# One routing stage reordered: chunk 2's routing ahead of chunk 3's statistics, in an attention and expert kernel

### What is the reference?

```python
def reference(x, ...):
    x = x + layernorm(attention(layernorm(x)))      # 2 x 1024 tokens, width 512, 16 heads, causal, alibi
    x = x + layernorm(ffn(layernorm(x)))
    return x

def ffn(x, gate_w, w1, w2, w3, sw1, sw2, sw3, expert_bias):
    xt = x.reshape(2048, 512)
    scores = sigmoid(xt @ gate_w.T)                             # 8 experts
    _, sel = top_k(scores + expert_bias, 2)
    top_scores = take_along_axis(scores, sel, axis=1)
    order = argsort(sel.reshape(-1), stable=True)               # rows sorted by expert
    routed_in = xt[order // 2] * top_scores.reshape(-1)[order][:, None]
    routed_out = grouped_swiglu(routed_in, w1, w2, w3, counts)  # bf16, hidden 352
    shared = silu(xt @ sw1.T) * (xt @ sw3.T) @ sw2.T            # fp32
    return shared.at[order // 2].add(routed_out)
```

### What does the change do?

In the last part of the plan chunk 2's logits, choice of experts and rank are done before the statistics of chunk 3's second layernorm; TensorE takes rank 2 ahead of the third shared unit of chunk 2. The scaling of chunk 2's eight row tiles on ScalarE is cut into pieces of three, one, two and two tiles ("rows"), put between other units; three more row tiles get buffers of their own in place of the ring. Chunk 3's residual addition is split, two tiles on VectorE and two on GpSimd, and the high and low parts of chunk 3's transposed input are made by halves. TensorE does the first product of shared unit 0 of chunk 3 ("half") before rank 3, and the second product behind it, with the count after that. Three low parts of chunk 2 move to other places. The work done is the same.

```diff
@@ -254,23 +254,27 @@
         ("norm", 2, 3), ("norm", 2, 4), ("root", 2, 1), ("xs", 0, 1), ("route", 1), ("hid", 1, 1),
         ("norm", 2, 5), ("hid", 1, 2), ("proj", 3, 0), ("rank", 1), ("pos", 1), ("tr", 2, 0),
         ("tr", 2, 1), ("hilo", 2), ("xs", 1, 0), ("proj", 3, 1), ("gate", 2), ("norm", 3, 0),
-        ("root", 3, 0), ("norm", 3, 1), ("hid", 2, 0), ("logits", 2), ("x1", 3), ("norm", 3, 3),
-        ("norm", 3, 4), ("xs", 1, 1), ("root", 3, 1), ("norm", 3, 5), ("hid", 2, 1), ("route", 2),
-        ("hid", 2, 2), ("tr", 3, 0), ("tr", 3, 1), ("high", 2, 2), ("rank", 2), ("pos", 2),
-        ("xs", 2, 0), ("hilo", 3), ("gate", 3), ("xs", 2, 1), ("logits", 3), ("low", 2, 2),
-        ("route", 3), ("pos", 3), ("xs", 3, 0), ("xs", 3, 1), ("table",), ("hid", 3, 0), ("high", 3, 0),
+        ("root", 3, 0), ("norm", 3, 1), ("x1", 3),
+        ("hid", 2, 0), ("logits", 2), ("high", 2, 0), ("pool low", 2, 0), ("xs", 1, 1), ("route", 2),
+        ("rows", 2, 0, 0, 3), ("norm", 3, 3), ("norm", 3, 4), ("root", 3, 1), ("norm", 3, 5),
+        ("hid", 2, 1), ("pos", 2), ("hid", 2, 2), ("high", 2, 1), ("rows", 2, 0, 3, 4), ("xs", 2, 0),
+        ("tr", 3, 0), ("tr", 3, 1), ("rows", 2, 1, 0, 2), ("hilo", 3), ("gate", 3), ("logits", 3),
+        ("high", 2, 2), ("rows", 2, 1, 2, 4), ("xs", 2, 1), ("route", 3), ("pos", 3), ("low", 2, 1),
+        ("low", 2, 2), ("xs", 3, 0), ("xs", 3, 1), ("table",), ("hid", 3, 0), ("high", 3, 0),
         ("low", 3, 0), ("hid", 3, 1), ("high", 3, 1), ("low", 3, 1), ("hid", 3, 2),
         ("high", 3, 2), ("low", 3, 2), ("experts",)]
-PE_FROM = ("hid", 2, 2)
-PE_LAST = [("hid", 2, 2), ("tr", 3, 0), ("tr", 3, 1), ("rank", 2), ("gate", 3), ("logits", 3),
-           ("rank", 3), ("count",), ("hid", 3, 0), ("hid", 3, 1), ("hid", 3, 2)]
+PE_FROM = ("hid", 2, 0)
+PE_LAST = [("hid", 2, 0), ("logits", 2), ("hid", 2, 1), ("rank", 2), ("hid", 2, 2), ("tr", 3, 0),
+           ("tr", 3, 1), ("gate", 3), ("logits", 3), ("half", 3, 0), ("rank", 3), ("hid", 3, 0),
+           ("count",), ("hid", 3, 1), ("hid", 3, 2)]
 PE_PLAN = PLAN[:PLAN.index(PE_FROM)] + PE_LAST + PLAN[-1:]
-LATE = [u[1:] for u in PLAN if u[0] == "low"]
+LATE = [u[1:] for u in PLAN if u[0] in ("low", "pool low")]
 SEATED = [u for u in PE_PLAN if u[0] in ("tr", "proj", "gate", "logits", "hid", "rank", "count")]
 ROOTS = [(0, 0), (0, 1)] + [u[1:] for u in PLAN if u[0] == "root"]
 SEATS = 4
 RING = 4
-LATE_ROWS = (20, 21, 22, 23, 28, 29, 30, 31)
+LATE_ROWS = (16, 17, 18, 20, 21, 22, 23, 28, 29, 30, 31)
+ROWS_IN_FIRST = 7
 G_PARTS = ((slice(0, P), slice(0, MT - 1)), (slice(0, MROWS[-1]), slice(MT - 1, MT)))
 
 
@@ -489,9 +493,10 @@
             sil = place(a, "sil", [P, 4, TS], F32)
             gin_lo.append(place(a, f"gin_lo{CHUNKS - 2}", [P, MT, CH], F32R))
 
-        late_rows = [y_c[1][:, :, :].rearrange("p t d -> p (t d)")[:, n * WIDE // 2:(n + 1) * WIDE // 2]
-                     for n in range(len(LATE_ROWS) - 1)]
-        late_rows.append(y_c[2][:, 0:2, :].rearrange("p t d -> p (t d)")[:, 0:WIDE // 2])
+        late_rows = []
+        for n in range(len(LATE_ROWS)):
+            y, at = y_c[1 + n // ROWS_IN_FIRST], n % ROWS_IN_FIRST * WIDE // 2
+            late_rows.append(y[:, :, :].rearrange("p t d -> p (t d)")[:, at:at + WIDE // 2])
 
         def rows_at(n):
             if n in LATE_ROWS:
@@ -596,6 +601,7 @@
         c_std = sem("c_std")
         c_y1 = sem("c_y1")
         c_x1 = sem("c_x1")
+        c_x1_pool = sem("c_x1_pool")
         x1_stored = sem("x1_stored")
         c_xn = sem("c_xn")
         c_xhi = sem("c_xhi")
@@ -845,6 +851,8 @@
 
             def residual_out(n):
                 sp.wait_ge(c_x1, n + 1)
+                if n == CHUNKS - 1:
+                    sp.wait_ge(c_x1_pool, 1)
                 sp.dma_start(x1_d[n], x_c[:, :, :]).then_inc(x1_stored, 16)
 
             def residual_in(n):
@@ -1076,7 +1084,14 @@
                             out_offset=bass.IndirectOffsetOnAxis(place_c[:, c, k, t:t + 1], 0),
                             in_=rows_at(n), in_offset=None
                             ).then_inc(xs_late if n in LATE_ROWS else xs_out[n % RING], 16)
-                elif u[0] == "hid" and u[1:] not in LATE:
+                elif u == ("x1", CHUNKS - 1):
+                    c = CHUNKS - 1
+                    wait_alone(pool, c_x, 16 * (c + 1))
+                    wait_alone(pool, c_y1, c + 1)
+                    for t in range(2, TT):
+                        last = pool.tensor_tensor(x_c[:, t, :], y_c[c % 3][:, t, :], x_c[:, t, :], ALU.add)
+                    last.then_inc(c_x1_pool, 1)
+                elif u[0] == "pool low" or u[0] == "hid" and u[1:] not in LATE:
                     _, c, m = u
                     r = MROWS[m]
                     wait_alone(pool, c_ghi, c * MT + m + 1)
@@ -1231,13 +1246,15 @@
                     act.wait_ge(g_out, 16 * 4 * c)
                 act.copy(g_hi[0:r, m, :], g_c[0:r, m, :]).then_inc(c_ghi, 1)
 
-            def act_rows(c, k):
+            def act_rows(c, k, first=0, end=TT):
                 act.wait_ge(c_weight, c + 1)
                 act.wait_ge(c_xn, c + 1)
-                for t in range(TT):
+                for t in range(first, end):
                     n = 2 * TT * c + TT * k + t
                     if n >= RING and n not in LATE_ROWS:
                         act.wait_ge(xs_out[n % RING], 16 * ring_use(n))
+                    if n in (LATE_ROWS[0], LATE_ROWS[ROWS_IN_FIRST]):
+                        act.wait_ge(c_xs, n)
                     act.copy(rows_at(n)[:, D:].bitcast(I32),
                              sent_c[:, n:n + 1].to_broadcast([P, (WIDE - D) // 2]))
                     act.activation(rows_at(n)[:, 0:D], y_c[c % 3][:, t, :], ACT.Copy,
@@ -1308,9 +1325,9 @@
                     act.wait_ge(c_use, used(u))
                     act.copy(logT_c[:, :], ps[:, bank(u), :]).then_inc(c_free[slot(u)], 1)
                 elif u[0] == "logits":
+                    act.wait_ge(c_use, used(u))
                     if u[1]:
                         act.wait_ge(c_weight, u[1])
-                    act.wait_ge(c_use, used(u))
                     act.activation(sc_c[:, 0, :, :],
                                    ps[:, bank(u), 0:TT * E].rearrange("p (t e) -> p t e", e=E),
                                    ACT.Sigmoid).then_inc(c_free[slot(u)], 1)
@@ -1320,7 +1337,7 @@
                     act_hidden(*u[1:])
                 elif u[0] == "high":
                     high_hidden(*u[1:])
-                elif u[0] == "xs":
+                elif u[0] == "rows" or u[0] == "xs" and u[1] != 2:
                     act_rows(*u[1:])
                 elif u[0] == "experts":
                     act_experts()
@@ -1539,12 +1556,14 @@
                 elif n == 2:
                     dve.wait_ge(c_x, 16 * (c + 1))
                     dve.wait_ge(c_y1, c + 1)
-                    for t in range(TT):
+                    for t in range(TT if c < CHUNKS - 1 else 2):
                         last = dve.tensor_tensor(x_c[:, t, :], y[:, t, :], x_c[:, t, :], ALU.add)
                     last.then_inc(c_x1, 1)
                 elif n == 3:
                     wait_alone(dve, c_x1, c + 1)
                     for t in range(TT):
+                        if t == 2 and c == CHUNKS - 1:
+                            dve.wait_ge(c_x1_pool, 1)
                         last = dve.bn_stats(st_c[:, t, :], x_c[:, t, :])
                     cc.post(last)
                 else:
@@ -1684,14 +1703,18 @@
                 dve.tensor_tensor(g_lo[0:r, m, :], g_c[0:r, m, :], g_hi[0:r, m, :],
                                   ALU.subtract).then_inc(c_glo, 1)
 
-            def last_high():
+            def last_hilo():
                 c = CHUNKS - 1
+                dve.wait_ge(c_use, used(("hid", c - 1, MT - 1)))
                 for h in range(2):
                     v = ("tr", c, h)
                     dve.wait_ge(c_free[slot(v)], freed(v))
-                dve.wait_ge(c_use, used(("hid", c - 1, MT - 1)))
-                for d in range(DC):
-                    dve.tensor_copy(xT_hi[:, d, :], xT[:, d, :]).then_inc(c_xhi, 1)
+                    for d in range(2 * h, 2 * h + 2):
+                        dve.tensor_copy(xT_hi[:, d, :], xT[:, d, :]).then_inc(c_xhi, 1)
+                    for d in range(2 * h, 2 * h + 2):
+                        dve.wait_ge(c_xhi, DC * c + d + 1)
+                        dve.tensor_tensor(xT_lo[:, d, :], xT[:, d, :], xT_hi[:, d, :], ALU.subtract
+                                          ).then_inc(c_xlo, 1)
 
             def dve_experts():
                 dve.wait_ge(unused_done, 1)
@@ -1764,7 +1787,8 @@
                     norm(u[1], 2)
                 elif u[0] == "hilo":
                     if u[1] == CHUNKS - 1:
-                        last_high()
+                        last_hilo()
+                        continue
                     for d in range(DC):
```

(36 more changed lines are left out.)

### Where does the old version spend its time?

One profiled execution on the slowest core, in us unless ns is written; L12 is line 12 of the kernel. 1 busy time (PEld: TensorE's weight loads), 2 busy tenths in 40 slices (PEclk: granted clock), 3 DMA queues, 4 the chain that ended last, 5 costly groups with the idle time before them and its releaser, 6 DMA issues. The chain is left out here.

```text
span 798.9 us, 14133 instructions
## 1 busy us (share of the span) xinstructions
PE 744.3 (93%) x4450; PEld 475.6 (60%) x4450; DVE 471.5 (59%) x1169; ACT 382.6 (48%) x748; POOL 344.7 (43%) x439
## 2 busy tenths in 40 slices
PE   4999999979999999999999999899999599999996
PEld 3888887745445555545445443356656467777774
DVE  5635447765666666666666512749687734554376
ACT  4222222125666565666656654643567744444321
POOL 5700041383564757576655511204354533454432
PEclk9999999979999999999999999999999799999998
DMA  8854678670526698988987142262554338999386
GB/s 283 261 206 179 209 251 268 206 176 11 109 64 139 107 171 148 170 144 168 265 154 142 44 149 84 56 195 106 206 183 151 137 96 188 226 222 234 98 253 240
DMA packets 114533, 133.81 MB, mean 167 GB/s; under 512 B 58400, under 2 KB 75680, under 8 KB 113952
## 3 DMA queue, kind: packets, MB, share of 16 engines
q1 hardware_dynamic: 95664, 104.67, 48.3%
q0 software_dynamic: 16688, 21.84, 12.8%
q10 hardware_dynamic: 2112, 6.42, 2.6%
HBM read 84.59 MB, written 50.87 MB: 170 GB/s over the span
## 5 line engine op out<-in xcount | busy, mean ns | idle before, releaser
L1389 DVE CUSTOM_DVE_ANT_0 ps<-ps,alibi 128x1024 f32<-128x1024 f32 (+7 forms) x256 | 191.7, 777 | 108.8 <-PE ps L1809 80.7
L1170 ACT ACTIVATE probs<-ps,key_bias 128x512 f32<-128x512 f32 (+3 forms) x384 | 193.6, 584 | 124.4 <-PE ps L1900 112.1
L986 POOL TENSOR_SCALAR alibi<-rel_b,slp 128x256 f32<-128x256 f32 x128 | 117.1, 925 | 137.2 <-DVE xn_a L1363 69.3
L1926 PE MATMUL ps<-probs,ones 128*32 128x512 f32 (+3 forms) x768 | 145.6, 499 | 0.0
L1926 PE MATMUL ps<-probs,v_st 128*32 128x512 f32 (+3 forms) x672 | 126.2, 496 | 0.2 <-ACT raw L1190 0.2
L1809 PE MATMUL ps<-k_st,q_st 96*128 96x512 f32 (+3 forms) x288 | 96.0, 388 | 10.5 <-DVE rowmax L1389 9.3
L1809 PEld LDWEIGHTS ps<-k_st,q_st 96*128 96x128 f32 x288 | 47.7, 188 | 66.4 <-DVE rowmax L1389 48.6
L1010 POOL TENSOR_SCALAR_AFFINE_SELECT probs<-probs 128x256 f32<-128x256 f32 x112 | 45.3, 408 | 86.5 <-ACT probs L1170 84.3
L1900 PE MATMUL ps<-q_st,k_st 98*128 98x512 f32 (+3 forms) x288 | 78.3, 361 | 4.5 <-ACT probs L1170 3.8
L1092 POOL DMA_INDIRECT results_by_token<-ro,sent_t x46 | 45.8, 995 | 60.0 <-ACT ro L1285 32.9
L1926 PEld LDWEIGHTS ps<-probs,v_st 128*32 128x32 f32 x672 | 33.7, 109 | 58.7 <-issue 37.4
(11 more groups left out here) (194 smaller groups left out, 1313.2 us busy)
## 6 DMA issues: line engine op xcount, KB each, us to landing
qk_split<-qk_out SPq DMA_DIRECT2D x32, 512.0 KB, 4.2
q_st<-qk_split SPq DMA_DIRECT2D x36, 256.0 KB, 4.3
k_st<-qk_split SPq DMA_DIRECT2D x36, 256.0 KB, 6.5
w13r<-in_w POOLq DMA_DIRECT2D x16, 352.0 KB, 5.9
v_rows<-v_out SPq DMA_DIRECT2D x16, 256.0 KB, 2.2
attended<-raw SPq DMA_DIRECT2D x16, 256.0 KB, 3.3
att_c<-attended SPq DMA_DIRECT2D x4, 1024.0 KB, 7.6
rec_c<-one_over_sums SPq DMA_DIRECT2D x32, 128.0 KB, 4.9
```

The costliest lines, as they stand in the source:

```text
L986: pool.tensor_scalar(alibi[h % 2][:, cols], rel_b[:, cols], slp[:, it % GROUPS, h:h + 1], None, ALU.mult).then_inc(b_alibi, 1)
L1170: act.activation(probs[:, v % 4, e, 0:width], ps[:, score_bank(v, e), 0:width], ACT.Exp, bias=key_bias[it % 2][:, 2 * pair + e, j - 4 * qc ...
L1389: dve.tensor_tensor_reduce(scores, scores, alibi[h % 2][:, S - width:S], 1.0, -3e38, ALU.add, ALU.max, rowmax[:, h, i:i + 1]).then_inc(b_m ...
L1926: last = pe.matmul(ps[row:row + HD, VALUE_BANK, q0 - CH * qc:CH], lhsT, probs[:, v % 4, e, 0:width], start=j == 0, stop=j == 4 * qc + 3, t ...
```

### What were the times without the change?

| what | value |
| --- | --- |
| time, median of 3 runs | 801.09 us (798.94 to 801.63) |
| the profiled execution's own time; its span | 800.69 us; 798.9 us |
| TensorE (PE) busy, of the span | 744.3 us, 93% |
| VectorE (DVE), ScalarE (ACT), GpSimd (POOL) busy | 471.5, 382.6, 344.7 us |
| PE on the chain that ended last | 37% of the span; experts' lines L2047 8% and L2023 4% |
| 600 to 620 us: PE busy; granted clock | 19.59 of 20.00 us; 1.00 |
| 620 to 640 us: PE busy; granted clock | 10.78 of 20.00 us; 0.75 |
| 640 to 660 us: PE busy; granted clock | 18.64 of 20.00 us; 1.00 |
| 660 to 700 us: PE busy; share of the DMA engines | 40.00 of 40.00 us; 0.97 |

### Did it help?

Run time stayed within half a per cent, down by 0.47%.

The changed kernel took 797.42 us (794.55 to 801.06) against 800.82 us (797.48 to 804.66), 21 runs each: a ratio of 0.9953, 95% interval 0.9938 to 0.9969, by which it is 3.8 us faster. In a second comparison it took 795.34 us (4 runs) against 802.62 us (21 runs): 0.9901, interval 0.9885 to 0.9918. It is faster in both; how far is less certain than either interval says. One execution of all those told of here, in the experiment with the train held back, took 1199.58 us at a granted clock of 0.56 and is left out of its numbers.

The account below looks back on a forecast made before the run. TensorE, busy nearly all the time elsewhere, was taken to bound the kernel by its gap before the experts: 8.1 us of waits, less 1, plus 2, less 1, some 8 us; about 5.5 reach the end: 795.6 us, between 791.5 and 800.0.

Parts of the forecast that it names:

- the read-back's landing: Chunk 3's scattered rows ahead of the experts: read-back at about 646 us, an estimated 4 us to land, experts start near 650.
- Scaling out of the way of the sigmoid: ScalarE in chunk 3's gate stage: most of chunk 2's row scaling moves to earlier gaps, sigmoid near 629 us instead of 633.
- The end does not take all that TensorE gives: Experts' start: shared units end some 8 us earlier, experts six earlier because they need chunk 3's rows; about 5.5 reach the end.
- TensorE's 8.1 us of waits: TensorE behind chunk 3's last transposes: 2.6 us for the logits and 5.5 us for the ranks, less 1 that stays.
- The low clock in unit 0: Chunk 3's first shared unit on TensorE: the lower clock behind the wait for the ranks costs about 2 us, to be regained.
- The later layernorm: Chunk 3's layernorm now stands behind route 2, which costs its transposes about 1 us.
- The half of a shared unit in front of the ranks: TensorE's wait for chunk 3's ranks: filled by 12 matmuls 0.23 us apart, about 2.8 us.
- The strongest way to the other side: Route 2 and split rows delay chunk 3's square root and transposes 5 us or more, GpSimd slows VectorE: about 804 us; slower 0.09.

### Why was the prediction right, and what it didn't see?

The forecast was 795.6 us and faster, 5.5 us less than before; the two comparisons gave 797.42 us (ratio 0.9953, or 3.8 us less) and 795.34 us (0.9901, or 7.9 us less). The events of the traces bear the sum out: it put chunk 3's sigmoid 4 us earlier, the read-back's landing at 4 us and the experts 5.5 to 6 us earlier, and they came 4.2 us earlier, 4.07 us and 5.2 to 6.1 us earlier.

**The main cause.** The kernel is faster because the routed experts start 5.2 to 6.1 us earlier, counted from VectorE's cast that writes the places of chunk 1 (58.76 and 59.33 us before, 53.27 and 53.55 us changed), and everything behind takes the same 142.6 to 143.1 us. Two things had to come forward for this. The rows that the experts read come 3.8 us earlier: the read-back is issued 49.2 us behind that cast instead of 53.0. And TensorE's three shared units of chunk 3 end 7.6 us earlier (VectorE's last product of them starts at 49.96 us instead of 57.51).

**Scaling out of the way of the sigmoid.** The prediction said that ScalarE's row scaling holds up chunk 3's logits and sigmoid, and that taking it out brings both forward by 4 us. The sigmoid came 4.2 us earlier (31.2 us instead of 35.4), the places of chunk 3 4.1 to 4.3. With chunk 2's rows scaled again in two uncut pieces, and the rest of the change kept, the sigmoid was back at 35.45 us and the time from the places of chunk 1 to the experts ("the stretch") at 57.59 us, 801.03 us in all. Cutting and moving this scaling is thus the largest single part of the change. But it works in two ways, and that run undoes both: it frees the sigmoid, and it has chunk 2's rows ready for GpSimd 3.4 us earlier. What later places cost by themselves is shown by the run that puts a whole shared unit in front of chunk 3's ranks (the tokens' ranks within their experts, from which the places are worked out): the places came 2.7 us later, GpSimd began chunk 2's rows as early as in the changed kernel, and the last row came 2.4 us and the experts 2.1 to 2.4 us later.

**The end does not take all that TensorE gives.** The prediction put 8 us on TensorE and 6 on the experts' start, since the rows have to be scattered and read back first. That is what happened: TensorE waits 3.41 us for the read-back in front of the experts. Filling TensorE's wait for the ranks in the kernel before, with half a shared unit and nothing else, gave 1.4 to 1.9 us of stretch and 801.02 us against 802.62 (0.9979, interval 0.9951 to 1.0006), although TensorE's shared units ended 3.3 to 3.9 us earlier: its rows came no earlier. And the whole unit in front of the ranks, in place of half of one, made the stretch 2.1 to 2.4 us longer, although TensorE was ready 2.28 us before the rows.

**The reserve on either side.** In the changed kernel TensorE ends its shared units at 648.95 us; with the 1.34 us that VectorE's last product takes where that is the wait, it would be ready at 650.3, and the rows let it start at 652.36: 2.1 us to spare. Before, the rows would have been there at about 654.7 us (read-back issued at 650.63 and the 4.07 us from there to the first product of the changed kernel), 1.6 us ahead of TensorE's 656.34. So the change went over from one limit to the other, and the gain is what both allow. That is why the 7.6 us on TensorE and the 3.8 us on the rows both differ from the 5.5 us of the end.

**Where the early routing of chunk 2 comes in.** The prediction did not price this. GpSimd issues a scatter every 1.27 us, and chunk 3's eight queue behind chunk 2's eight, in a train of 16; the train starts 3.4 us earlier (26.07 instead of 29.45 us behind the places of chunk 1), 2.7 us of it because chunk 2 is routed ahead of chunk 3's statistics and has its places earlier. With the train held back by one added wait to 30.5 us, the last scatter came at 49.93 us instead of 45.76, and the stretch was 57.85 us. (The clock had fallen too in that execution and chunk 3's places came 2.9 us later, but GpSimd scattered without a pause, so the train set the last row.) Starting the train 4 to 5 us earlier still brought nothing (53.38 us): then chunk 3's rows wait for their own places. The two limits lie within a microsecond of each other in the changed kernel. The prediction let the rows come earlier by as much as their places did; that GpSimd was free in time for it was not in its working, and to that extent it was right by luck.

**What brought nothing.** With chunk 3's additions back on VectorE the stretch was 53.26 us. The split saves VectorE almost nothing: its two additions took 2.38 us, and all four, where GpSimd did nothing beside them, 2.50 us. One addition on VectorE took 0.69 us, but 1.77 us where it ran beside GpSimd's, which took 1.74 us each. The 3.59 us for four in the kernel before have one slow addition too (1.78 us), which ran beside a subtraction of two tensors on GpSimd (1.42 us). The Trainium skill, in "GPSIMD Engine Reference", section "Engine selection", calls GpSimd about twice as slow as VectorE for an elementwise operation on two tensors. The trace has 1.74 us beside 0.69 us, which is 2.5 times.

**The terms.** Of TensorE's 8.1 us of waits 1 was to stay; about 2 did (0.74 us in front of the logits, 0.53 more for the copies of the transposes, 0.69 new in front of the last shared unit), and so the units ended 7.6 us earlier and not 8. The low clock in unit 0, priced at about 2 us, cost 1.8 and 2.1 us in the two profiles of the kernel before, by the starts of its matmuls. The later layernorm was priced at 1 us for chunk 3's transposes, twice what it cost. The half of a shared unit in front of the ranks was priced at 2.8 us and took 2.9. The landing of the read-back was estimated at 4 us and took 4.07. The strongest way to the other side was that chunk 3's statistics are held up by 5 us while GpSimd's additions slow VectorE. The second did occur (1.77 us for 0.69), the first did not: the transposes came 0.5 us later.

**What stays open.** The two ratios lie on either side of the stretch's 5.5 us (3.8 us and, by 0.9901 of 802.62 us, 7.9 us), and their intervals don't overlap. Two variants whose stretch is that of the changed kernel, the one with the additions back on VectorE and the one with chunk 2's places earlier, gave 0.9961 and 0.9957, close to the first; the second rests on 4 executions. Part of the difference may be the start of the stage, which scattered over 3.1 us between two profiles of one kernel, and another part may be the clock, told below; how often it falls in the changed kernel was not measured. The moved low parts, the three added row buffers and the high and low parts by halves were not taken out one by one.

### What carries over to other kernels?

When work is moved forward on one engine, follow the result to the next consumer that has two suppliers: here the experts wait for TensorE's own units and for rows that pass through ScalarE, VectorE, GpSimd and a DMA, and they start at the later of the two, however early the other is. Work that fills an idle engine must not stand in front of what the other chain waits for: in the kernel before, half a unit in front of the ranks gained 1.4 to 1.9 us; in the changed one a whole unit in place of the half cost 2 us. And compare profiles from an event just ahead of the change, not from the start of the span: here 1.5 us of scatter in the earlier stages hid a quarter of the gain.

### What did the runs show of the hardware?

TensorE's granted clock was not the same in executions with the same order of work. In the last 7 us ahead of the half unit the changed kernel's TensorE waits 1.55 us for ScalarE's copies of the transposes and 0.74 us for the logits' input. In the two profiles of the changed kernel the clock stayed at 1.00 (2.4 GHz) behind these waits, as it did in five variants with the same waits. In two others with the same two waits it was 0.50 (1.2 GHz) from the logits on: in the profile without the half unit, and in the one with GpSimd's train held back, whose window reads:

```profile
630.00:634.00 4.00, 3.97 (x13) 0.50 0.23 75
```

In the latter the logits took 1.85 us instead of 1.03 and the half 5.2 instead of 2.9, and the ranks, ready at 634.2 us, had to wait for it until 636.9. So in that execution the half delayed the ranks by 2.7 us. In the kernel before, whose waits there are 2.6 and 5.5 us, the clock was 0.50 at the start of unit 0 in both profiles.

GpSimd needed 0.9 us from the end of the cast that writes chunk 3's places to the start of their first scatter where it stood idle, and 1.1 us in the changed kernel, where its last scatter of chunk 2 had just ended. The last scatter took 2.44 us from its start until SyncE saw it landed. Of the 7.5 us from its start to the experts' first product, 0.9 us were SyncE reading one row number into a register, and a little more was TensorE's wait for the small load of token numbers behind the transposed rows. With both taken out for the first tile it was 6.3 us.
